# Which rows a stacking transfer writes: every fourth row of a half, or sixteen neighbours

### Which function is being tuned?

```python
x = x + tanh(g_xattn) * attention(layernorm(x), ctx, ctx, mask, Wq, Wk, Wv)
x = x + tanh(g_ffn) * moe(layernorm(x), Wg, W1, W2, W3)

# attention, for each head (depth 16), queries q and keys k of 256 tokens:
scores = q @ k.T / sqrt(16) - (1 - mask) * 1e9 - causal
out    = softmax(scores) @ v
# moe, for each expert e and the tokens that chose it:
u, w = x @ W1[e], x @ W2[e]
y    = (u * sigmoid(u) * w) @ W3[e]
```

### Which lines change?

The slice of partitions that a stacking transfer writes gets another start and a step. Before, copy r of a half went to the rows 16r to 16r+15 of the half; now it goes to rows r, r+4, r+8, up to r+60. The source, the bytes, the number and order of the transfers and the semaphores are as before. Queries and keys are laid out by the same function, so in the score matmul each row of a query still meets its key's row; only the order of the 64 rows of the contraction is another.

```diff
             for parity in parities:
                 for r in copies:
-                    rows = slice(64 * parity + DEPTH * r, 64 * parity + DEPTH * (r + 1))
+                    rows = slice(64 * parity + r, 64 * (parity + 1), 4)
                     engine.dma_start(dst[rows, :, :].bitcast(fp32).rearrange("p i s -> p (i s)"),
                                      parts[part][64 * parity:64 * (parity + 1), :, :].bitcast(fp32)
                                      .rearrange("p k s -> p (k s)")).then_inc(done, 16)
```

### What did one profiled run look like?

One profiled execution on the slowest core, in us unless ns is written; L12 is line 12 of the kernel. 1 busy time (PEld: TensorE's weight loads), 2 busy tenths in 40 slices (PEclk: granted clock), 3 DMA queues, 4 the chain that ended last, 5 costly groups with the idle time before them and its releaser, 6 DMA issues.

```text
span 540.6 us, 9617 instructions
## 1 busy us (share of the span) xinstructions
PE 483.6 (89%) x2722; PEld 328.8 (61%) x2723; DVE 285.0 (53%) x934; ACT 233.5 (43%) x522; POOL 159.7 (30%) x159
## 2 busy tenths in 40 slices
PE   6669798989898989898769999999999999999981
PEld 5546576757575767665658465665666566566650
DVE  4058697969696978798592232233233223223330
ACT  2148587868677767786100222222222222222220
POOL 4320111102020201100165034434443443443422
PEclk9969899989898999999995999999999999999996
DMA  4979698988979696921100022322232232233321
GB/s 133 156 192 129 185 141 223 133 214 129 225 111 230 98 214 110 171 86 36 41 0 29 21 40 39 45 52 39 40 57 39 39 49 48 39 47 50 40 30 19
DMA packets 37415, 50.24 MB, mean 93 GB/s; under 512 B 4944, under 2 KB 24016, under 8 KB 37392
## 3 DMA queue, kind: packets, MB, share of 16 engines
q1 hardware_dynamic: 24752, 34.23, 33.3%
q0 software_dynamic: 7824, 11.15, 13.2%
q10 hardware_dynamic: 4816, 4.59, 2.9%
HBM read 23.73 MB, written 9.44 MB: 61 GB/s over the span
## 4 chain that ended last, share of the span: by engine, by line
PE 55%; DMA 13%; DVE 12%; SPq 7%; issue 6%; POOL 3%; ACT 1%; POOLq 0%; DVEq 0%; ACTq 0%
PE bank L1138 25%; PE bank L1154 12%; DMA q_stack<-q_parts 10%; SPq L292 6%; DVE probs L685 3%; PE bank L1001 3%; PE bank L1147 3%; PE bank L929 3%; PE bank L1015 2%; PE bank L988 2%; DMA out_rows<-y,scatter_row 2%; DVE probsT L693 2%; PE bank L1128 2%; POOL x_res L409 1%; PE bank L917 1%
## 5 line engine op out<-in xcount | busy, mean ns | idle before, releaser
L1138 PE MATMUL bank<-w_sb,rowsT 128*128 x312 | 147.3, 595 | 0.8 <-ACT rowsT L602 0.7
L524 ACT ACTIVATE probs<-probs,neg_max 128x256 f32<-128x256 f32 x256 | 113.5, 502 | 8.7 <-DVE neg_max L685 8.2
L685 DVE CUSTOM_DVE_ANT_0 probs<-bank,penalty 128x256 f32<-128x256 f32 x256 | 95.6, 418 | 36.9 <-PE bank L988 23.1
L880 DVE TENSOR_TENSOR hid<-bank,sig 128x512 f32<-128x512 f32 x39 | 27.0, 692 | 148.1 <-ACT sig L594 148.1
L462 POOL DMA_INDIRECT out_rows<-y,scatter_row x39 | 61.9, 1587 | 128.9 <-DVE y L887 119.9
L602 ACT ACTIVATE rowsT<-bank 128x256 f32<-128x256 f32 x39 | 15.0, 384 | 157.0 <-PE bank L1128 157.0
L1138 PEld LDWEIGHTS bank<-w_sb,rowsT 128*128 128x128 f32 x312 | 55.5, 190 | 43.3 <-issue 41.8
L1001 PE MATMUL bank<-ident,probs 128*128 128x128 f32 x512 | 81.0, 284 | 0.0
L1154 PE MATMUL bank<-w_sb,hidT 128*128 x312 | 73.7, 380 | 0.9 <-ACT hidT L598 0.9
L1001 PEld LDWEIGHTS bank<-ident,probs 128*128 128x128 f32 x512 | 60.9, 146 | 17.9 <-issue 10.7
L1154 PEld LDWEIGHTS bank<-w_sb,hidT 128*128 128x128 f32 x312 | 56.4, 190 | 7.7 <-issue 1.6
(11 more groups left out here) (135 smaller groups left out, 506.6 us busy)
## 6 DMA issues: line engine op xcount, KB each, us to landing
w_sb<-in_L_ffn_W SPq DMA_DIRECT2D x24, 512.0 KB, 7.5
q_stack<-q_parts SPq DMA_DIRECT2D x62, 128.0 KB, 5.0
k_stack<-k_parts SPq DMA_DIRECT2D x60, 128.0 KB, 5.2
out_rows<-x_res SPq DMA_DIRECT2D x8, 256.0 KB, 2.9
xn_rows<-xn_b SPq DMA_DIRECT2D x8, 256.0 KB, 5.4
c_in<-in_ctx ACTq DMA_DIRECT2D x7, 256.0 KB, 2.7
x_in<-in_x ACTq DMA_DIRECT2D x7, 256.0 KB, 7.7
mask_in<-in_mask_BxS_ik ACTq DMA_DIRECT2D x7, 128.0 KB, 8.0
```

What stands on the lines that cost most here:

```text
L524: ins = act.activation(probs[:, n % NSM, t, :], probs[:, n % NSM, t, :], ACT.Exp, bias=neg_max[:, n % NSM, t:t + 1], scale=-1.0)
L685: ins = dve.tensor_tensor_reduce(out=probs[:, n % NSM, t, :], in0=score_bank(b_par, n)[:, t * S:(t + 1) * S], in1=penalty[b_par][:, t, :], ...
L1138: ins = pe.matmul(dst[par][:, :], rowsT[:, par, k * P:(k + 1) * P], w[:, bass.ds(e * (KC * H) + k * H, H)], start=k == 0, stop=k == KC - 1)
```

### What were the times without the change?

| | before |
|---|---|
| median of three runs | 546.85 us (543.37 to 549.0) |
| profiled execution, device time | 542.34 us |
| its span, first to last instruction | 540.6 us |
| mean granted TensorE clock | 0.953 |
| busy: TensorE, VectorE, ScalarE, GpSimd | 89%, 53%, 43%, 30% |
| chain that ended last: `q_stack` transfers | 10% of the span |
| chain that ended last: SyncE at L292 | 6% of the span |

### Faster or slower?

Faster: a run takes 6.4% less time than it did.

The kernel with the change takes 511.65 us, median of four runs (509.89 to 512.45), beside 546.95 us for the kernel before (543.37 to 549.0). The ratio is 0.936, with a 95% interval of 0.930 to 0.941: 35 us less. The forecast was 530 us with a range of 522 to 541, so the direction held and the size did not. The profiled execution has a span of 508.1 us at a mean granted clock of 0.980 (before: 540.6 us, 0.953). Instructions, packets and bytes are the same.

What follows compares the result with a forecast made beforehand. It took TensorE's wait for stacked queries, set by the DMA rate of their writes, as the bound. 14 us from seven rounds plus about 5 us in the first, less 2 us, gave 17 us: 530 us, range 522 to 541.

Steps and rivals of the forecast that it cites:

- the stage goes by DMA rate: Stacking of queries before the scores: DMA rate per byte, not issuing, sets its time; 1.05 MB at some 125 GB/s takes 8.4 us.
- the rival: Stack transfers: reads or each packet set the rate, unchanged; landings 0.5 us later, 551 us; no chance of its own given.
- The forecast's doubling: Stack transfers: spread rows reach eight DMA ports, not four, so the rate about doubles and 8.4 us becomes 4.2 us.
- The landing: Middle round: the last of eight query transfers lands about 3.4 us after its issue, near 197.1 instead of 199.97.
- The first round: First round, where keys and queries queue together and the last lands 11.03 us after issue: about 5 us goes.
- the give-back: Vector and scalar work, nearly always busy in the first round, may take back 2 us of the gain.
- TensorE gets back only what it idled: Waits for queries: the gain is limited to TensorE's idle time, 24.0 us in all; 2.0 us taken from each of seven rounds.
- the forecast's 17 us: Whole kernel: total gain of 14 us from seven rounds and about 5 us from the first, less 2 us taken back.

### Why the prediction had the right direction and too small a gain

**The cause.** Each stacking transfer wrote sixteen neighbouring rows, and such a write is slow: 113 GB/s with all DMA engines busy. Spread over every fourth row of the half, the same transfers land in 2.3 us instead of 5.0, the first scores of a round no longer wait for queries, and the kernel went from 546.95 to 511.65 us. That ended waits of about 2 us a round and, with them, falls of TensorE's clock to half. With the queries alone spread it took 513.52 us and with the keys alone 539.23 us, beside 542.86 us for the kernel before (both compute other scores with the same work). So it is the queries' writes, the last before the wait.

**That the stage goes by DMA rate, and the write side sets it: right.** Reads, bytes and packets are the same in all variants, so a limit on the read side or per packet, the rival, would have left the rate alone. It rose from 113 GB/s at a DMA share of 1.00 to 201 GB/s at 0.62. The forecast's doubling had no row of its own behind it; measured, the transfers now go as fast as they are issued. Two of its readings were loose and change nothing: the eight transfers took 5.1 us to issue, not 4.9, and the engines were at nine tenths or more in nearly all slices, not in all. Writing every second row of 32 gave 511.96 us, the same as every fourth row of 64, so what counts isn't the reach over the whole half. The Trainium skill (SBUF — State Buffer, Door 1: The DMA port swizzle) puts 16 neighbouring rows on four ports, and both 0 to 31 and 0 to 63 on eight; the runs agree with that order. They don't show ports themselves. Writes to rows far apart that share few ports weren't tried, and why full engines would now do 324 GB/s (the estimate 201 / 0.62), almost three times the old rate and not twice, stays open.

**The landing: taken too long.** The forecast let the last transfer land 3.4 us after its issue, the shortest time seen before; it was 2.3 us at the median. This cost little, for landing earlier than TensorE asks for the stack brings nothing: 2.0 us a round was taken for the wait where 2.2 us were found. After the change other work ends the round, and the rest of the early landing is slack.

**The first round and the give-back: both taken somewhat too large.** About 5 us were expected up to the first score. The two profiles differ by 9.4 us there, but single executions vary: two with equally slow transfers reached it at 25.0 and 25.2 us, against 31.1 in the profile before. Against those two it is about 3.4 us (25.0 to 21.64), and 2.7 us with every second row written (22.28). The 2 us that vector and scalar work were to take back were not taken: a round at full clock fell from 27.84 to 25.58 us.

**The step that failed: "TensorE gets back only what it idled".** It put TensorE's clock at nothing. In or right behind the idle wait the granted clock fell to half, and the first matmuls of the next round ran slowly: 0.68 over 4.36 us before, 1.00 over 3.11 us after for the same step. Filling the wait with five unused products, transfers as slow as ever, took the kernel from 542.86 to 530.46 us, 12.4 us (6 to 15 us by its interval); the same edit without the products gave 543.32 us, no change. From 530.46 us to the 511.96 us of every second row, measured beside it, are 18.5 us more, which is what the faster landing is worth with the clock held up. The profiles of these two differ by 18.7 us: 2.7 us up to the first score, 4.0 us in the first of the seven rounds, 13.5 us in the other six, and 1.5 us the other way behind them. So the forecast's 17 us were the wait and the start, nearly right in sum by some luck (14 us forecast for the rounds where 17.5 went, 5 us for the start where 2.7 went), and the missing term was about 12 us of clock.

Half of that term could be read beforehand: the clock's row in the page before dips in five of its first thirteen slices, and behind five of the seven waits there is a fall that costs about 1.2 us (29.03 against 27.84 us), 6 us in all. The other half could not. That profile had fewer falls than most executions: its mean clock was 0.953, and the thirteen executions of the kernel before beside the experiments had 0.938 to 0.953, with 0.944 in the middle. A profile of equally slow transfers with the wait left idle had the clock at half for 31 us in its rounds, where that one had 17; at 1.2 us for each 3.4 us this is, by estimate, 11 us.

In the runs that gave these terms the kernel before took 542.86 us, and the gain is 30.9 us; in the runs with the change it took 546.95 us and the gain was 35.3 us. The kernel with fast writes was at 511.7 and 512.0 us in both. So 4 us of the 35.3 are a difference between two sets of runs of the same kernel before. More falls of the clock would do that, but no clock is on record for that set, and its cause stays open.

The Trainium skill (TensorE: Matmul & The Clock Gate, HAM oscillation — how this bites in real kernels) describes this pattern, a wait for DMA behind which the next work starts at a low clock, with waits of 3 to 5 us in its example. The filled wait agrees with the pattern, with 12.4 us; here waits of about 2 us were enough.

### What carries over to other kernels?

When DMA engines are fully busy yet move a third of what they move in the same trace for other transfers (here 113 against 341 to 417 GB/s), look at which partitions the slow ones write, and spread the rows of each single transfer; where rows are contracted by a matmul, their order is free as long as both operands share it. When such a wait ends at TensorE, price two things: the idle time itself, and the matmuls behind it at the lower clock, read from the granted clock of the windows behind the wait, and from more than one execution, since the falls differ between them. If the wait can't be removed, unused products in it may pay: here 2% (1.1 to 2.8%) for five products a round.

### What did the runs show of the hardware beyond expectation?

- Transfers within SBUF of 64 rows of 2 KB into 16 rows of 8 KB ran at 113 GB/s with DMA share 1.00 (120 GB/s at 1.09 where only keys passed) into neighbouring rows, and at 201 GB/s with share 0.62 into every fourth row; landings 5.0 to 5.2 us against 2.3 us, and 2.6 us for every second row.
- An idle wait of about 2 us a round went with falls of the granted clock to half behind it; filled with 2.2 us of unused matmuls, the clock was 1.00 from the second round's start to the last round's end.
- The falls differ between executions of the same transfers: rounds at 0.90 of 30.2 us and at 0.94 of 28.8 us in one execution, and one round at 1.00 of 27.84 us in another; at half clock in the rounds 31 us in the first, 17 us in the second.
